# Moving the output projection one chunk later and Wo behind the second transposed attention output

## The edit

O of chunk c moves to chunk c + 3; the first two chunks' O run in chunk 4, and two chunks' O in chunk 30. V of chunk 6 moves from chunk 4 to chunk 3. GpSimd asks for the eight parts of Wo when the transposition of chunk 1 has landed. `ao` has three buffers, `aot` still two. SyncE's order is another: the first three residual loads (`xr`) go behind the transpositions of chunks 6 and 7, `t_ao` goes to the end of each turn, and stores run one turn later. The amount of computation stays.

```diff
@@ -16,7 +16,7 @@
 NSEQ = 16
 D = 1024
 VW = 16 * 65
-XS, XR, QLR, VR, NSM, LAG = 4, 3, 7, 6, 8, 2
+XS, XR, QLR, VR, AOR, NSM, LAG = 4, 3, 7, 6, 3, 8, 2
 
 MEAN, VAR, VE, Y0, YT, RSTD, AMAX, MX, LSH, REC, SQN, BNS = 0, 1, 2, 3, 4, 5, 6, 7, 8, 9, 10, 12
 SMW = 24
@@ -48,7 +48,7 @@
 
     s = c // 2
     x = [("KQ"[c % 2 == 0], s + 1, g) for g in range(4)]
-    v, f, o = halves("V", c + 2), halves("F", c - LAG), halves("O", c - LAG)
+    v, f, o = halves("V", c + 2), halves("F", c - LAG), halves("O", c - LAG - 1)
     if c < 2:
         v4, v5 = halves("V", 4), halves("V", 5)
         return ([halves("TX", 4, 5), v4, halves("TR", 0) + v5[:1], v5[1:] + halves("TR", 1)],
@@ -56,9 +56,13 @@
     if c == 2:
         return [f[:1] + x[:1] + halves("TR", 6), x[1:2] + halves("TR", 7) + [("RS", 0, 1)], f[1:] + x[2:3], x[3:]]
     if c == 3:
-        return [f[:1] + x[:1], f[1:] + x[1:2], x[2:3] + halves("O", 0), x[3:] + halves("O", 1)]
-    if c >= NC - 2:
-        return [f[:1], f[1:], o[:1], o[1:]]
+        return [f[:1] + x[:1], f[1:] + x[1:2], x[2:3] + halves("V", 6)[:1], x[3:] + halves("V", 6)[1:]]
+    if c == 4:
+        return [halves("O", 0) + x[:1], f[:1] + x[1:2], f[1:] + x[2:3] + halves("O", 1)[:1], x[3:] + halves("O", 1)[1:]]
+    if c == NC - 2:
+        return [f[:1], f[1:], o, halves("O", c - LAG)]
+    if c == NC - 1:
+        return [f[:1], f[1:]] + [[g] for g in halves("O", c - LAG)]
     return [f[:1] + x[:1], f[1:] + x[1:3], x[3:] + v[:1] + o[:1], v[1:] + o[1:]]
 
 
@@ -139,7 +143,7 @@
         kt = [sb(f"kt{i}", 2048, BF16) for i in range(2)]
         vv = [sb(f"vv{i}", VW, BF16) for i in range(VR)]
         ee = [sb(f"ee{i}", 1024, BF16) for i in range(4)]
-        ao = [sb(f"ao{i}", 1024, BF16) for i in range(2)]
+        ao = [sb(f"ao{i}", 1024, BF16) for i in range(AOR)]
         aot = [sb(f"aot{i}", 1024, BF16) for i in range(2)]
         zb, tb = sb("zz", 1024, F32), sb("tt", 1024, F32)
         zz, tt = [[t[:, h * 512:(h + 1) * 512] for h in range(2)] for t in (zb, tb)]
@@ -233,7 +237,7 @@
             need(sync, "v", ("norm", c, 3))
             need(sync, "t", ("O", c - 2, 1) if c >= 2 else ("TR", 1 - c, 1))
             op(lambda: sync.dma_start_transpose(view(aot[c % 2], 0, (128, 8), (1, 128)),
-                                                view(ao[c % 2], 0, (128, 8), (1, 128))), f"tao{c % 2}", c, 16)
+                                                view(ao[c % AOR], 0, (128, 8), (1, 128))), f"tao{c % 2}", c, 16)
 
         def store(sync, c):
             need(sync, "p", ("add", c, 1))
@@ -271,28 +275,33 @@
             t_ql(sync, 5)
             t_ao(sync, 1)
             t_xn(sync, 6)
-            for c in range(3):
-                load_xr(sync, c)
             load_x(sync, 8)
             t_xn(sync, 7)
             t_ql(sync, 6)
             t_ql(sync, 7)
-            t_ao(sync, 2)
+            for c in range(3):
+                load_xr(sync, c)
             for c in range(4, NC):
-                t_ao(sync, c - 1)
-                if c == 4:
+                if c == 5:
                     store(sync, 0)
-                store(sync, c - 3)
+                if c >= 5:
+                    store(sync, max(c - 4, 1))
                 if c < NC - 5:
                     load_x(sync, c + 5)
                 if c < NC - 4:
                     t_xn(sync, c + 4)
                     t_ql(sync, c + 4)
-                load_xr(sync, c - 1)
+                if c == 5:
+                    load_xr(sync, 3)
+                if c >= 5:
+                    load_xr(sync, c - 1)
+                if c == 4:
+                    t_ao(sync, 2)
+                t_ao(sync, c - 1)
+            store(sync, NC - 4)
+            load_xr(sync, NC - 1)
             t_ao(sync, NC - 1)
             for c in (NC - 3, NC - 2):
-                if c == NC - 2:
-                    load_xr(sync, NC - 1)
                 store(sync, c)
             store_last(sync)
             for i in range(XR):
@@ -370,13 +379,13 @@
         def norm(v, c, b):
             need(v, "t", ("A", c, b))
             if b == 0:
-                if c >= 2:
-                    landed(v, f"tao{c % 2}", c // 2 - 1)
+                if c >= AOR:
+                    landed(v, f"tao{(c - AOR) % 2}", (c - AOR) // 2)
             p = pav[b % 2]
             rc = sm[:, C_RS + 4 * (b % 2):C_RS + 4 * (b % 2) + 4]
             op(lambda: v.reciprocal(rc, view(p, 64, (66, 4))), "v")
             own(v, "v")
-            op(lambda: v.tensor_tensor(view(ao[c % 2], b * 256, (64, 4), (1, 64)), view(p, 0, (66, 4), (1, 64)),
+            op(lambda: v.tensor_tensor(view(ao[c % AOR], b * 256, (64, 4), (1, 64)), view(p, 0, (66, 4), (1, 64)),
                                        bass.AP(sm, C_RS + 4 * (b % 2), [[SMT, 128], [1, 4], [0, 64]]), ALU.mult),
                "v", ("norm", c, b))
 
@@ -859,18 +868,18 @@
                 rcast(p, i)
                 if i == 5:
                     rstd(p, 6)
-                    load_w(p, 3, range(4))
             rstd(p, 7)
-            load_w(p, 3, range(4, 8))
+            landed(p, "tao1", 0)
+            load_w(p, 3, range(8))
             held = None
-            for c in range(3, NC):
+            for c in range(4, NC):
                 for b, gap in enumerate(slot_gaps(c)):
                     todo = [held] if held else []
                     held = None
                     for g in gap:
                         if g[0] == "O":
                             todo.append(g)
-                    if b == 3:
+                    if b == 3 and todo:
                         held = todo.pop()
                     if b == 0 and 4 <= c < NC - 4:
                         for g in todo:
```

## What the kernel has to compute

```python
def reference(x, Wq, Wk, Wv, Wo, rhs):        # x: 16 x 2048 x 1024, float32; weights 1024 x 1024
    xn = layernorm(x)
    q, k, v = (heads(xn @ W.T) for W in (Wq, Wk, Wv))        # 16 heads of 64
    # each query sees the 128 keys that end at itself, by chunks of 128 queries and 256 keys
    s = softmax(band(q @ k.T / 8)) @ v        # back to 16 x 2048 x 1024
    s = s @ Wo.T
    # int8 product: rows of xn and columns of rhs each scaled by their largest absolute value / 127
    g = silu((round(xn / xs) @ round(rhs / rs)) * xs * rs)
    return x + s * g
```

## Where the time went without the edit

| | |
|---|---|
| Time, median of 3 (lowest, highest) | 690.78 us (688.21, 697.52) |
| The profiled execution's own time, and its span | 697.79 us, 696.2 us |
| Spans of its cores, shortest and longest | 684.3, 696.2 us |
| Busy share of PE, DVE, ACT, POOL | 95%, 69%, 49%, 26% |
| PE busy from 200 to 600 us | 400.00 us |
| PE busy from 660 us to the end (36.2 us) | 30.29 us |
| A load of a 256 KB part of Wo, from issue to landing (median of 8) | 16.7 us |

### One profiled run, no edit

How to read it: one execution, slowest core, us unless ns; L and a number is a source line. 1 busy time by engine, 2 the same in 40 slices (tenths; PEclk the granted TensorE clock), 3 DMA queues, 4 the chain that set the end, 5 groups by cost and what they waited for, 6 DMA issues and landing times.

```text
span 696.2 us, 16947 instructions; the slowest of 8 cores (684.3 to 696.2 us)
## 1 busy us (share of the span) xinstructions
PE 661.2 (95%) x5724; PEld 410.8 (59%) x5724; DVE 478.4 (69%) x936; ACT 340.9 (49%) x467; POOL 179.0 (26%) x295
## 2 busy tenths in 40 slices
PE   1899996999999999999999999999999999999987
PEld 1784564666666566666655666666556666665543
DVE  4547863667776776777677677777777677755595
ACT  2434874255554455555444455554454555534441
POOL 4601860222222212122222122122221222211122
PEclk9999999899999999999999999999999999999999
DMA  6997899856355543544544446546454463442134
GB/s 160 150 195 198 201 95 84 200 154 136 97 134 132 125 106 94 137 112 118 137 122 114 117 105 137 108 122 138 121 107 105 125 133 99 104 121 77 46 108 137
DMA packets 113172, 87.26 MB, mean 125 GB/s; under 512 B 95296, under 2 KB 95552, under 8 KB 113088
## 3 DMA queue, kind: packets, MB, share of 16 engines
q1 hardware_dynamic: 108048, 77.61, 47.4%
q0 software_dynamic: 4608, 8.39, 8.5%
q10 hardware_dynamic: 432, 0.16, 0.1%
HBM read 54.69 MB, written 16.78 MB: 103 GB/s over the span
## 4 chain that ended last, share of the span: by engine, by line
PE 83%; DMA 8%; DVE 4%; issue 2%; POOL 2%; ACT 1%; SPq 0%; DVEq 0%; POOLq 0%; ACTq 0%
PE pj L674 43%; PE pj L665 27%; PE psc L759 5%; DMA aot<-ao 4%; PE pav L787 4%; DMA wk<-wkt 3%; PE pav L789 2%; DMA xs<-x 1%; DVE sm L306 1%; DVE ee L368 1%; POOL wk L844 1%; PE pj L659 1%; ACT ee L575 0%; SPq L229 0%; DVE sm L338 0%
## 5 line engine op out<-in xcount | busy, mean ns | idle before, releaser
L828 POOL TENSOR_TENSOR xr<-tt,xr 128x512 f32<-128x512 f32 x63 | 79.7, 1266 | 392.0 <-DVE sm L377 332.7
L575 ACT ACTIVATE ee<-psc 128x1024 bf16<-128x1024 f32 (+1 forms) x128 | 128.2, 1002 | 98.1 <-PE psc L759 94.4
L674 PE MATMUL pj<-qrhs,qlt 128*128 128x512 bf16 x512 | 120.5, 379 | 0.0
L674 PE MATMUL pj<-wo,aot 128*128 128x512 bf16 x512 | 120.2, 379 | 0.0
L368 DVE TENSOR_TENSOR ee<-ee,mask_s 128x1024 bf16<-128x1024 bf16 (+1 forms) x116 | 114.0, 983 | 5.7 <-ACT ee L575 1.1
L665 PE MATMUL pj<-xnt,wq 128*128 128x256 bf16 x960 | 114.1, 275 | 2.2 <-DMA wq<-wqt 1.4
L665 PE MATMUL pj<-xnt,wk 128*128 128x256 bf16 x960 | 114.2, 275 | 0.8 <-DMA wk<-wkt 0.8
L674 PE MATMUL pj<-wv,xnt 128*128 128x512 bf16 x480 | 113.4, 379 | 0.0
L403 DVE TENSOR_TENSOR tt<-pj,gg 128x512 f32<-128x512 f32 x64 | 44.2, 691 | 94.9 <-PE pj L674 91.5
L665 PEld LDWEIGHTS pj<-xnt,wq 128*128 128x128 bf16 x960 | 93.4, 99 | 20.0 <-issue 2.7
L665 PEld LDWEIGHTS pj<-xnt,wk 128*128 128x128 bf16 x960 | 93.5, 99 | 18.5 <-issue 1.3
(11 more groups left out here) (111 smaller groups left out, 683.5 us busy)
## 6 DMA issues: line engine op xcount, KB each, us to landing
xs<-x SPq DMA_DIRECT2D x32, 512.0 KB, 5.1
xr<-x SPq DMA_DIRECT2D x32, 512.0 KB, 3.9
y<-xr SPq DMA_DIRECT2D x31, 512.0 KB, 3.6
wq<-wqt POOLq DMA_DIRECT2D x8, 256.0 KB, 8.3
wk<-wkt POOLq DMA_DIRECT2D x8, 256.0 KB, 14.3
wv<-wvt POOLq DMA_DIRECT2D x8, 256.0 KB, 25.7
wo<-wot POOLq DMA_DIRECT2D x8, 256.0 KB, 16.7
gg<-rhst SPq DMA_DIRECT2D x3, 512.0 KB, 5.6
```

The lines of the kernel that those rows point to most:

```text
L575: op(lambda: a.activation(o, i, AF.Exp, scale=0.125), "a", ("exp", c, b))
L674: yield [lambda kc=kc: t.matmul(p[:], src[:, off + kc * step:off + kc * step + 128], w[:, kc * 1024 + j * 512:kc * 1024 + (j + 1) * 512], ...
L828: op(lambda: p.tensor_tensor(r, tt[h], r, ALU.add), "p", ("add", c, h))
```

## A guess before measuring

TensorE was taken to set the time almost everywhere, its steady part unchanged. A span of 684.3 us plus 1.6 us gave about 686 us; with 0.5 to 1 us gained at the end and 1 us for small waits: 686.3 us, between 682.5 and 691.5.

## Measured

The edit saved 0.54% of the run time.

| | before | after |
|---|---|---|
| Time, median of all 20 | 694.26 us | 689.06 us |
| Lowest and highest of the executions compared | 688.21 to 697.77 us (17) | 688.43 to 690.40 us (20) |
| Ratio of the compared executions | | 0.9946 (95%: 0.9923 to 0.9969) |
| Profiled execution, own time and span | 697.79, 696.2 us | 689.08, 687.5 us |

The account below looks back on a forecast made before the run.

Parts of the forecast that it names:

- the wait goes away: At the start on core 7: VectorE's 9.3 us wait for a transposed attention output, TensorE's 6.8 us behind it and the lower clock vanish.
- the third buffer first and Wo's later load second: Why core 7's wait ends: chunk 3's normalization needs chunk 0's transposition, not chunk 1's, and Wo's traffic comes later; no separate sizes.
- 684.3 us as the goal for every core: Whole kernel: without the wait, every core comes near the undisturbed cores' span of 684.3 us.
- 1.6 us between span and time: Whole kernel: 1.6 us between the profiled execution's time and its span, added to 684.3 us, giving about 686 us.
- 0.5 to 1 us from the last chunks: At the end: chunk 30's extra output projection fills slots where TensorE waited for exponentials and masks, gaining 0.5 to 1 us.
- Wo lands in time: At the start: Wo, 16.7 us a part, has to land between about 106 us and the first output projection near 129 us.
- The rival in the prediction: Wo meets chunks 6 and 7's transpositions; chunk 6's V or first output projection waits, clock falls, about 697 us; no separate chance.
- 1 us allowed for small waits: On the slowest core: 1 us left for small waits.

## Looking back

### Why the prediction was right about the cause and wrong about the size

**The main cause.** The time fell by 0.54% because the load of Wo no longer runs in the stretch in which the attention output of chunk 1 is transposed. With Wo's load alone put back into the changed kernel, 5 of 10 executions were above 692 us again; with the whole change none of 20 was, and with Wo's load left out of the kernel before none of 12, against 6 of the 16 of the kernel before beside it. The disturbance took two forms in the trace of the kernel before. On one core the transposition took 27.7 us to land (4.9 us after), VectorE stood 9.3 us for its buffer and TensorE 6.8 us for VectorE; here each step is in the trace. On two other cores TensorE paused 2.6 and 3.4 us in the middle of a projection; that Wo's load brings these pauses about is shown, and by what way is not. Behind either the granted clock was 0.70 to 0.83 over 10 us, a mix of the levels of 2.4 and 1.2 GHz.

**Right: the wait goes away.** The prediction said that the slowest core's wait for the transposed attention output would vanish and the lower clock with it. It did: the issue of that transposition fell from 12.06 to 1.22 us, and the highest time from 697.8 to 690.4 us.

**Wrong: what carries it.** The prediction gave two reasons, the third buffer first and Wo's later load second, and weighed them only by the wait for the buffer. The third buffer put into the kernel before by itself gained nothing (ratio 0.9996, 0.9960 to 1.0033), since TensorE still paused 3.5 to 5.4 us on three cores; Wo's load left out by itself took the upper group away. That the second reason also ended pauses of which the prediction knew nothing was luck. I had looked at one core's wait and had taken the slowest core's story for that of all; core 3 of the kernel before paused 3.4 us without any wait for the buffer.

**Wrong: 684.3 us as the goal for every core.** This is the step that failed. The prediction took the two shortest spans for those of undisturbed cores, said that every core would come near them, and added 1.6 us between span and time, which gave 686 us. The 1.6 us held (687.5 to 689.08 us). But the time is that of the slowest of eight, and undisturbed cores differ by 3 us from their start: the first transposes of TensorE wait for the first rows of x and their normalization. The wait on core 1 of the kernel before, the goal, and on core 1 after, the slowest (total us, times, longest):

```profile
PE pj L659 <- DVE xnr L333: 12.2, 2, 10.2
...
PE pj L668 <- DVE xnr L342: 15.1, 2, 13.1
```

Core by core, in the profiled executions, with that longest wait taken from the span:

| core | first wait | span | difference |
|---|---|---|---|
| before, 1 | 10.2 us | 684.3 us | 674.1 us |
| before, 5 | 10.8 us | 684.7 us | 673.9 us |
| before, 4 | 12.2 us | 686.1 us | 673.9 us |
| after, 5 | 10.4 us | 684.8 us | 674.4 us |
| after, 7 | 12.4 us | 686.8 us | 674.4 us |
| after, 1 | 13.1 us | 687.5 us | 674.4 us |

All six agree within 0.5 us once the start is taken off; the seven other undisturbed cores give 674.0 to 674.9 us. The change alters nothing in this start, so an execution whose slowest core starts late ends near 689 us before and after. In each of the 20 executions after, four cores ended late, at 685.8 us or more, so that the fastest cores could not be the goal. The lower group of the kernel before already stood at that level: the lowest of the three times known to the prediction, 688.21 us, lay above its goal of 686 us.

**Wrong: 0.5 to 1 us from the last chunks.** The prediction let the extra output projection of chunk 30 fill time in which TensorE waits. Starts of the scores on core 5 of the kernel after, in chunks 30 and 31:

```profile
646.82 0.40 PE L768 MATMUL psc<-qt,kt 64*128 64x128 bf16 x8
650.95 0.40 PE L768 MATMUL psc<-qt,kt 64*128 64x128 bf16 x8
655.08 0.40 PE L768 MATMUL psc<-qt,kt 64*128 64x128 bf16 x8
657.49 0.40 PE L768 MATMUL psc<-qt,kt 64*128 64x128 bf16 x8
```

A slot with two groups of filler lasts 4.13 us and one with a single group 2.41 us. The extra group costs 1.72 us, its whole price: the 32 output-projection matmuls that end the kernel without a gap take 7.07 us, 1.77 us for 8. The idle time of the last chunks sits in other slots and stayed, 2.1 us in three waits on core 5, before and after:

```profile
PE pav L787 <- DVE ee L368: 2.1, 3, 1.0
...
PE pav L796 <- DVE ee L377: 2.1, 3, 1.0
```

The term is 0.

**Right: Wo lands in time.** The prediction had Wo asked for near 106 us and wanted near 129 us; on core 7 after, it was asked for from 97.3 us and wanted at 123.1 us, both earlier, with about as much room. TensorE stands 0.3 to 0.6 us where the output projection begins, and the profile names Wo in none of these waits. With the load moved alone in the kernel before, and the output projection where it was, TensorE waited 3.5 to 6.7 us for Wo and the kernel took 697.8 us. With the later output projection and Wo's load put back nothing was gained (ratio 1.0013). So the later output projection gains nothing by itself; it makes room for the move of the load. The rival in the prediction, that Wo now meets the transpositions of chunks 6 and 7, came partly true: on core 7 after, SyncE is held 11.9 us by the transposition of chunk 6's gate input. But in the trace nobody waits for that one.

**The size, put together.** Forecast were 686.3 us, between 682.5 and 691.5 us, and 689.06 us came. The forecast was 2.8 us low, about as much as the start makes: 2.9 us (13.1 us on the slowest core after, 10.2 us on the core taken as goal). The rest came out nearly right by luck: 1 us allowed for small waits less 0.5 to 1 us for the end left 0.4 us (686.3 less 685.9 us), and with nothing from the end 0.3 us came (674.4 against 674.1 us).

### What to carry to other kernels

When executions of a kernel fall into two groups, read the time of the lower one and ask what is missing in it: a change that removes a disturbance brings the upper group down to the lower and leaves that where it is. For the slowest of several cores, the goal is the slowest undisturbed core, not the fastest. And try to keep a load that is not urgent off a stretch in which transpositions must land soon; check first that what needs it can come later, since here the move alone cost 0.9%.

### What the runs showed of the hardware

**Bulk loads and transpositions in one stretch can lose most of the rate.** Between 95 and 105 us core 3 of the kernel before moved 60 GB/s at a share of 1.47 of the 16 DMA engines' time; with Wo's load moved it was 169 GB/s at 1.04. It need not come so: core 5, with Wo's load at its old place, moved 207 GB/s at 1.04. The transposition itself is late on every core. Chunk 1's took 3.6 to 12.1 us to issue and 7.9 to 27.7 us to land on all 24 cores traced with Wo's load at its old place, and 1.2 us and 4.4 to 5.1 us on all 32 with it moved or left out. So loads of GpSimd delay transpositions that SyncE issues. The Trainium skill states in DMA: Bandwidth & Descriptors, Issuing engines are not separate DMA queues, that DMAs of all issuing engines end on the same 16 DMA engines and interleave. The trace agrees, with the issue of one transposition at 12.06 us beside Wo's load and 1.22 us without it; that the rate falls so far is not said there.

**TensorE's pauses may be late instructions.** All five paused cores, two of the kernel before and three of it with the third buffer, stand at the same place, behind the eighth matmul of one projection, for 2.6 to 5.4 us. Ahead of it, the packet of a DMA queue that the profile calls an instruction queue, 16 KB, took long on four of them. The queues of the kernel before on core 3 from 102 to 103 us (packets, MB, share of 16 engines' time in this 1 us):

```profile
q1 hardware_dynamic: 102, 0.03, 156.4%
q8 instruction: 1, 0.02, 11.4%
q0 software_dynamic: 6, 0.01, 6.5%
```

and of the kernel before with the third buffer, on core 4 in the same stretch:

```profile
q8 instruction: 1, 0.02, 25.5%
```

That is 1.8 us (0.114 x 16) and 4.1 us for a packet; on the other three paused cores it was 5.2 to 5.4 us, and on cores without a pause 0.9 to 1.6 us. Two of these had a transposition as late as the paused cores: core 7 of the kernel before (27.7 us to land, 0.9 us for the packet) and core 0 of the changed kernel with Wo's load put back (22.2 and 1.2 us). So the pause goes with the late packet and not with the late transposition, though on core 3 1.8 us is hardly more than 1.6 us. No run tried it by itself, and why one core is struck and its neighbour is not stays open.

**Of each pair of cores one starts late.** In the profiled execution after, TensorE's first wait was 10.0 and 13.1 us on cores 0 and 1, and 10.0 and 12.4 us on cores 6 and 7. Over 20 executions the earlier core of each of the four pairs ended at 684.1 to 685.8 us and the later at 685.8 to 688.8 us, 0.3 to 4.1 us apart, and either may be the later. The Trainium skill, in HBM Reference, Specifications (TRN2), has two cores share the bandwidth of one memory domain. The trace is consistent with that, and no run here tried a core without its neighbour.
